# A two-layer attention and feed-forward kernel: row maxima of the scores read one bank at a time, all jobs placed anew

### Which function is being tuned?

```python
# x: 16 x 512 x 128 float32; 16 heads of 8; two layers, attn_a + ffn, then attn_b + ffn
def attn(x, qkv_w, qkv_b, out_w, out_b):
    qkv = x @ qkv_w + qkv_b
    q, k, v = jnp.split(qkv, 3, axis=-1)      # each to 16 heads of 8
    q, k = apply_rotary(q), apply_rotary(k)
    scores = jnp.einsum('bhqd,bhkd->bhqk', q, k) * HEAD_DIM ** (-0.5)
    weights = jax.nn.softmax(scores, axis=-1)
    attn = jnp.einsum('bhqk,bhkd->bhqd', weights, v)
    return merge_heads(attn) @ out_w + out_b
def ffn(x):
    h = layernorm(x) * ln_gamma + ln_beta
    y = jax.nn.silu(h @ dequant(fc1_q, fc1_scales) + fc1_bias)
    return x + 0.5 * (y @ dequant(fc2_q, fc2_scales) + fc2_bias)
x = x + attn(layernorm(x), *attn_a); x = x + ffn(x)
x = x + attn(layernorm(x), *attn_b); x = x + ffn(x)
```

### Which lines change?

`JOINED` becomes False. The two score matmuls of a `max` job then write two banks that are taken from the ring of four one by one, each signals by itself, and VectorE takes each bank's maxima in a reduction of its own over 512 elements: 256 reductions in place of 128. The number of banks, the matmuls, `ACT_RING` and `PBUF` stay. The code for both forms is in the kernel already (it is printed above); only the switch and the table `PLACES` differ. The table gets new sort keys for almost every job on all engines: among others most of the rotary steps and the first stores of the parts move against each other and against the feed-forward weights' preparation, the weights of the second layer are loaded later, and `exp`, `pv` and the dense jobs of the last half stand in another order. The `max` jobs keep their places to within 0.05.

```diff
-JOINED, VEC_BANKS, ACT_RING, PBUF = True, 4, 3, 12
+JOINED, VEC_BANKS, ACT_RING, PBUF = False, 4, 3, 12
 ...
 PLACES = {
-    ('warm_up',): (-64.15, -29.82),
+    ('warm_up',): (-64.15, -29.81),
-    ('ln_stat',): (-298.08, -85.58, -27.31, -27.27, 45.28, 57.07, 73.33, 89.13),
+    ('ln_stat',): (-152.48, -152.47, -31.88, -31.87, 46.10, 56.95, 76.95, 92.94),
-    ('x_t',): (-63.92, -63.91, 0.67, 1.93, 51.16, 59.96, 80.02, 93.17),
+    ('x_t',): (-88.42, -82.45, 1.35, 1.36, 52.19, 59.75, 80.58, 95.76),
-    ('swap',): (-320.02, -12.91, 3.41, 14.06, 51.78, 62.00, 84.61, 96.68),
+    ('swap',): (-147.99, -145.11, 3.02, 13.07, 52.68, 60.61, 83.95, 97.51),
-    ('rope',): (-53.67, -47.57, -21.12, -9.85, 52.91, 63.68, 84.15, 97.77),
+    ('rope',): (-109.63, -77.45, -14.69, -8.08, 52.73, 60.22, 85.57, 101.57),
-    ('rope_sum',): (-37.77, -34.62, -18.71, 17.78, 53.05, 62.84, 86.23, 101.11),
+    ('rope_sum',): (-86.12, -70.40, -10.83, 14.79, 53.15, 61.33, 91.51, 101.81),
-    ('first_parts',): (-298.04,),
+    ('first_parts',): (-288.12,),
-    ('stack',): (-260.19, -259.71, -122.87),
+    ('stack',): (-169.51, -169.50, -68.18),
-    ('prepare',): (-106.24,),
+    ('prepare',): (-43.61,),
...
-    ('max',): (0.30, 1.30, 2.30, 3.30, 4.30, 5.30, 6.32, 7.30, 8.31, 9.30, 10.30, 11.32, 12.32, 13.30, 14.31, 15.30,
...
+    ('max',): (0.30, 1.31, 2.30, 3.30, 4.30, 5.30, 6.30, 7.30, 8.30, 9.30, 10.31, 11.30, 12.30, 13.30, 14.31, 15.34,
...
-    ('split_max',): (-22.83, -10.85, -10.52, -7.35, 1.43, 17.29, 18.51, 31.60, 38.25, 39.20, 42.86, 47.15, 50.11,
-        53.89, 60.77, 72.17, 80.39, 81.46, 87.16, 89.56, 92.84, 101.33, 106.12, 106.72, 112.36, 112.37, 124.15, 124.32,
-        125.92, 132.80, 144.75, 152.00),
+    ('split_max',): (-20.03, -18.53, -8.80, 0.65, 12.81, 16.50, 19.86, 28.21, 43.01, 43.77, 45.85, 47.13, 49.58, 56.69,
+        59.83, 70.47, 77.12, 81.10, 91.02, 92.31, 100.30, 100.59, 105.66, 105.67, 107.15, 116.44, 116.45, 126.60,
+        126.61, 128.47, 140.59, 140.60),
...
-    ('exp',): (8.81, 9.45, 11.41, 12.57, 15.23, 15.70, 16.21, 17.34, 18.46, 19.48, 20.32, 21.32, 22.43, 22.93, 24.31,
...
-        142.06, 143.72, 144.52, 145.65, 150.65, 154.99, 155.71),
+    ('exp',): (8.62, 11.25, 11.56, 13.06, 14.51, 15.33, 16.39, 17.30, 18.35, 19.67, 20.73, 21.91, 22.55, 23.42, 24.88,
...
+        140.38, 143.52, 146.84, 151.25, 157.18, 157.89, 174.45),
...
-        144.65, 148.36, 151.37, 155.70, 156.11, 156.12, 163.92, 163.93),
...
+        151.89, 157.33, 157.88, 172.03, 175.17, 177.34, 179.46, 179.47),
-    ('weights',): (-6.11, -2.96, 2.11, 2.12, 10.74),
+    ('weights',): (18.53, 18.54, 18.55, 21.97, 22.69),
-    ('x_biased',): (19.18, 42.92, 43.59, 44.19, 87.51, 123.23, 138.06, 188.31),
+    ('x_biased',): (10.47, 32.53, 59.48, 73.09, 78.72, 82.81, 164.76, 189.48),
-    ('out',): (31.61, 44.80, 60.93, 80.56, 105.48, 128.24, 140.84, 197.24),
+    ('out',): (30.48, 48.64, 60.51, 80.50, 105.54, 126.59, 144.99, 206.27),
-    ('ln_post',): (33.12, 49.42, 62.21, 82.67, 112.19, 131.69, 164.13, 206.12),
+    ('ln_post',): (35.65, 51.24, 61.64, 83.29, 106.85, 129.65, 177.16, 228.52),
-    ('h_t',): (39.02, 51.94, 64.66, 84.34, 110.64, 133.28, 166.47, 243.95),
+    ('h_t',): (39.15, 52.90, 65.92, 84.93, 110.20, 130.91, 196.41, 273.20),
-    ('fc1', 0): (40.92, 54.25, 70.84, 86.95, 113.16, 134.95, 174.79, 267.71),
+    ('fc1', 0): (41.79, 54.26, 67.69, 85.62, 112.75, 132.49, 210.66, 276.62),
-    ('silu', 0): (40.66, 53.75, 67.50, 86.96, 112.38, 135.03, 180.22, 269.46),
+    ('silu', 0): (41.88, 53.49, 64.55, 85.66, 112.96, 133.19, 220.71, 255.61),
-    ('fc2', 0): (43.83, 56.48, 73.02, 88.69, 127.90, 188.35, 223.90, 350.25),
+    ('fc2', 0): (45.71, 56.44, 73.02, 88.56, 123.27, 203.90, 267.22, 303.22),
-    ('fc2', 1): (44.79, 56.59, 73.07, 88.84, 129.17, 238.71, 317.99, 364.48),
+    ('fc2', 1): (45.82, 56.56, 73.40, 92.63, 131.19, 233.71, 302.15, 328.64),
-    ('layer_weights',): (-44.59,),
+    ('layer_weights',): (42.26,),
...
 }
```

More of the change, by code:

```diff
@@ L73 @@
 PLACES = {
-    ('warm_up',): (-64.15, -29.82),
-    ('ln_stat',): (-298.08, -85.58, -27.31, -27.27, 45.28, 57.07, 73.33, 89.13),
-    ('ln_in',): (-80.45, -76.06, -0.37, -0.36, 46.05, 59.62, 73.36, 90.96),
-    ('x_t',): (-63.92, -63.91, 0.67, 1.93, 51.16, 59.96, 80.02, 93.17),
-    ('pick_tables',): (-67.57,),
-    ('qk',): (-48.28, -47.54, 2.03, 3.38, 52.02, 61.82, 82.95, 96.17),
-    ('swap',): (-320.02, -12.91, 3.41, 14.06, 51.78, 62.00, 84.61, 96.68),
-    ('rope',): (-53.67, -47.57, -21.12, -9.85, 52.91, 63.68, 84.15, 97.77),
@@ L82 @@
-    ('rope_sum',): (-37.77, -34.62, -18.71, 17.78, 53.05, 62.84, 86.23, 101.11),
-    ('split_hi',): (-25.39, -22.26, 7.75, 21.66, 55.64, 67.84, 88.40, 99.54),
-    ('split_rest',): (-33.93, -33.92, -15.86, 12.64, 55.84, 64.24, 87.62, 102.17),
-    ('first_parts',): (-298.04,),
-    ('split_mid',): (-32.30, -29.46, 14.48, 26.62, 57.06, 65.03, 90.95, 101.19),
-    ('split_lo',): (-28.97, -28.76, -4.88, 17.49, 56.42, 68.89, 91.55, 105.56),
-    ('other_parts',): (-289.42,),
-    ('stack',): (-260.19, -259.71, -122.87),
@@ L90 @@
-    ('prepare',): (-106.24,),
-    ('pick', 1): (-10.76, -10.75),
-    ('pick', 0): (-16.07, -13.90),
-    ('max',): (0.30, 1.30, 2.30, 3.30, 4.30, 5.30, 6.32, 7.30, 8.31, 9.30, 10.30, 11.32, 12.32, 13.30, 14.31, 15.30,
[9 rows of a table removed]
-    ('split_max',): (-22.83, -10.85, -10.52, -7.35, 1.43, 17.29, 18.51, 31.60, 38.25, 39.20, 42.86, 47.15, 50.11,
-        53.89, 60.77, 72.17, 80.39, 81.46, 87.16, 89.56, 92.84, 101.33, 106.12, 106.72, 112.36, 112.37, 124.15, 124.32,
-        125.92, 132.80, 144.75, 152.00),
-    ('clear',): (-33.22, -32.65),
@@ L107 @@
-    ('max_t',): (4.77, 10.47, 14.30, 17.85, 21.51, 26.55, 28.54, 33.15, 38.42, 42.87, 46.04, 50.57, 55.00, 59.53,
-        61.28, 71.72, 79.54, 84.64, 89.20, 92.64, 99.00, 102.20, 104.76, 110.90, 115.26, 116.18, 121.75, 127.07,
-        129.25, 132.74, 135.88, 139.59),
-    ('exp',): (8.81, 9.45, 11.41, 12.57, 15.23, 15.70, 16.21, 17.34, 18.46, 19.48, 20.32, 21.32, 22.43, 22.93, 24.31,
[8 rows of a table removed]
-    ('constants',): (-112.74, -70.54),
[9 rows of a table removed]
-    ('part_out', 0): (None, None, -17.36, 23.10, 56.57, 62.32, 87.27, 101.55),
@@ L130 @@
-    ('weights',): (-6.11, -2.96, 2.11, 2.12, 10.74),
-    ('part_out', 1): (None, None, -12.48, 28.37, 59.29, 66.65, 91.77, 107.84),
-    ('part_out', 2): (None, None, 19.46, 28.40, 61.11, 70.90, 91.93, 107.85),
-    ('x_biased',): (19.18, 42.92, 43.59, 44.19, 87.51, 123.23, 138.06, 188.31),
-    ('low_stack',): (None, 24.29, 61.37, 97.04),
-    ('o_copy',): (27.14, 41.35, 59.04, 78.18, 101.84, 119.55, 134.13, 162.97),
-    ('o_t',): (27.75, 42.90, 59.57, 79.71, 103.09, 125.29, 136.25, 171.67),
@@ L137 @@
-    ('high_stack', 0): (None, 28.51, 77.54, 108.61),
-    ('attn_t',): (29.02, 43.95, 60.52, 80.36, 104.13, 127.69, 139.11, 187.88),
-    ('high_stack', 1): (None, 28.92, 78.74, 114.54),
-    ('out',): (31.61, 44.80, 60.93, 80.56, 105.48, 128.24, 140.84, 197.24),
-    ('high_stack', 2): (None, 39.37, 80.68, 118.99),
-    ('post_stat',): (31.65, 48.64, 60.97, 80.72, 106.97, 128.63, 162.42, 203.09),
-    ('ln_post',): (33.12, 49.42, 62.21, 82.67, 112.19, 131.69, 164.13, 206.12),
-    ('x2_base',): (39.33, 48.94, 72.71, 84.07, 122.29, 146.13, 187.93, 333.94),
@@ L145 @@
-    ('h_t',): (39.02, 51.94, 64.66, 84.34, 110.64, 133.28, 166.47, 243.95),
-    ('fc1', 0): (40.92, 54.25, 70.84, 86.95, 113.16, 134.95, 174.79, 267.71),
-    ('silu', 0): (40.66, 53.75, 67.50, 86.96, 112.38, 135.03, 180.22, 269.46),
-    ('fc1', 1): (41.00, 55.61, 72.63, 87.06, 120.92, 170.20, 234.41, 291.86),
-    ('silu', 1): (40.75, 55.95, 69.58, 88.08, 120.42, 177.39, 226.53, 300.44),
-    ('fc2', 0): (43.83, 56.48, 73.02, 88.69, 127.90, 188.35, 223.90, 350.25),
-    ('fc2', 1): (44.79, 56.59, 73.07, 88.84, 129.17, 238.71, 317.99, 364.48),
@@ L152 @@
-    ('layer_weights',): (-44.59,),
+    ('warm_up',): (-64.15, -29.81),
+    ('ln_stat',): (-152.48, -152.47, -31.88, -31.87, 46.10, 56.95, 76.95, 92.94),
+    ('ln_in',): (-152.19, -152.18, -8.22, -6.36, 47.92, 59.37, 80.24, 95.03),
+    ('x_t',): (-88.42, -82.45, 1.35, 1.36, 52.19, 59.75, 80.58, 95.76),
+    ('pick_tables',): (-110.95,),
+    ('qk',): (-30.59, -30.58, 1.78, 2.87, 52.54, 60.48, 83.27, 98.14),
+    ('swap',): (-147.99, -145.11, 3.02, 13.07, 52.68, 60.61, 83.95, 97.51),
+    ('rope',): (-109.63, -77.45, -14.69, -8.08, 52.73, 60.22, 85.57, 101.57),
@@ new lines @@
+    ('rope_sum',): (-86.12, -70.40, -10.83, 14.79, 53.15, 61.33, 91.51, 101.81),
+    ('split_hi',): (-29.38, -23.84, 12.32, 16.57, 54.64, 62.35, 89.62, 101.33),
+    ('split_rest',): (-41.20, -40.97, -2.29, 6.22, 55.86, 63.61, 92.58, 103.69),
+    ('first_parts',): (-288.12,),
+    ('split_mid',): (-32.15, -32.14, 17.22, 19.50, 56.89, 62.81, 92.77, 101.56),
+    ('split_lo',): (-32.00, -31.99, 1.41, 10.63, 58.03, 66.17, 95.63, 104.60),
+    ('other_parts',): (-190.07,),
```

(44 more changed lines are left out.)

### What does the profiler show before the change?

The page is one execution under the profiler, slowest core; times in us unless marked ns, Lnnn a source line. Parts: engine busy times, 40 slices in busy tenths (PEclk is TensorE's granted clock), DMA queues, the critical chain, the costliest instruction groups (busy, mean ns, idle before and its releaser), DMA issues.

```text
span 263.1 us, 6471 instructions; the slowest of 8 cores (259.6 to 263.1 us)
## 1 busy us (share of the span) xinstructions
PE 236.4 (90%) x2352; PEld 120.3 (46%) x2352; DVE 210.2 (80%) x323; ACT 188.3 (72%) x369; POOL 128.8 (49%) x278
## 2 busy tenths in 40 slices
PE   0898688999998999997999999899899999997996
PEld 0644422334435635743463554344343554542686
DVE  3499799979998997998469999999999788762163
ACT  1624267798887788877856767887988888989631
POOL 4102635884335479666563597182626114426242
PEclk9999955999999999999999999999999999999999
DMA  5525746337302000125530303546003000000001
GB/s 123 140 74 144 227 131 178 107 94 212 81 4 83 1 4 2 33 83 153 161 105 1 82 2 92 156 106 169 10 1 86 4 1 24 5 1 4 1 13 50
DMA packets 32231, 19.40 MB, mean 74 GB/s; under 512 B 1732, under 2 KB 31560, under 8 KB 32200
## 3 DMA queue, kind: packets, MB, share of 16 engines
q1 hardware_dynamic: 32008, 18.92, 26.5%
q10 hardware_dynamic: 192, 0.07, 0.1%
HBM read 11.05 MB, written 7.67 MB: 71 GB/s over the span
## 4 chain that ended last, share of the span: by engine, by line
PE 63%; DVE 14%; issue 6%; ACT 5%; POOL 5%; DMA 5%; SPq 1%; ACTq 0%; POOLq 0%; DVEq 0%
PE o_bank L707 19%; PE act_bank L688 12%; PE vec_bank L675 11%; DVE neg_max L951 8%; PE vec_bank L832 5%; PE act_bank L823 4%; ACT probs L848 4%; PE act_bank L646 2%; PE vec_bank L774 2%; DMA qk_stack<-qk_dram 2%; DMA qk_dram<-parts 2%; DMA x_all<-in_x 1%; PE vec_bank L805 1%; PE act_bank L774 1%; PE act_bank L818 1%
## 5 line engine op out<-in xcount | busy, mean ns | idle before, releaser
L848 ACT ACTIVATE probs<-act_bank 128x512 f32<-128x512 f32 x256 | 139.1, 596 | 29.8 <-PE act_bank L688 20.9
L951 DVE TENSOR_REDUCE neg_max<-vec_bank 128x2 f32<-128x1024 f32 x128 | 150.9, 1215 | 8.8 <-PE vec_bank L675 8.2
L707 PE MATMUL o_bank<-probs,v_sb 128*32 128x256 f32 x1024 | 75.8, 390 | 0.0
L688 PE MATMUL act_bank<-qk_stack 64*128 64x256 bf16 x512 | 52.0, 279 | 6.6 <-ACT probs L848 5.3
L675 PE MATMUL vec_bank<-qk_stack 64*128 64x512 bf16 x256 | 51.7, 403 | 5.0 <-DVE neg_max L951 2.8
L688 PEld LDWEIGHTS act_bank<-qk_stack 64*128 64x128 bf16 x512 | 19.8, 95 | 35.1 <-ACT probs L848 24.4
L707 PEld LDWEIGHTS o_bank<-probs,v_sb 128*32 128x32 f32 x1024 | 23.9, 109 | 25.9 <-issue 13.3
L1153 POOL CAST max_parts<-neg_max 128x8 bf16<-128x8 f32 x32 | 6.1, 191 | 60.1 <-DVE neg_max L951 59.8
L675 PEld LDWEIGHTS vec_bank<-qk_stack 64*128 64x128 bf16 x256 | 12.5, 94 | 38.2 <-issue 20.1
L1000 DVE SCALAR_TENSOR_TENSOR act_sb<-fc_t,act_bank 128x512 f32<-128x512 f32 x16 | 11.0, 686 | 10.3 <-ACT fc_t L921 10.2
L823 PEld LDWEIGHTS act_bank<-hT,ints 128*128 128x128 f32 x128 | 16.8, 192 | 1.3 <-ACT hT L915 0.8
(11 more groups left out here) (100 smaller groups left out, 276.8 us busy)
## 6 DMA issues: line engine op xcount, KB each, us to landing
qk_stack<-qk_dram SPq DMA_DIRECT2D x10, 512.0 KB, 5.2
qk_dram<-parts SPq DMA_DIRECT2D x20, 192.0 KB, 2.4
qk_stack<-qk_dram SPq DMA_DIRECT2D x4, 384.0 KB, 3.7
qk_dram<-parts SPq DMA_DIRECT2D x12, 128.0 KB, 2.2
qk_dram<-parts SPq DMA_DIRECT2D x3, 288.0 KB, 4.3
rows_sb<-in_row_t SPq DMA_DIRECT2D x1, 704.0 KB
trig<-in_trig_t SPq DMA_DIRECT2D x2, 256.0 KB, 5.0
qk_stack<-qk_dram SPq DMA_DIRECT2D x2, 256.0 KB, 4.8
```

Source lines behind the costliest of these rows:

```text
L688: mm = nc.tensor.matmul(banks[s][:, a * HT:(a + 1) * HT], k_stack[item % 2][rows, 2 * g + a, kc * P:(kc + 1) * P], q_stack[item % 2][rows, ...
L707: mm = nc.tensor.matmul(o_bank[32 * j:32 * j + 32, HT * pair:HT * pair + HT], v_sb[item % 2][:, kc, col:col + VCOLS], probs[:, e % PBUF, s ...
L848: nc.scalar.activation(probs[:, u % PBUF, s].rearrange("p a n -> p (a n)"), act_bank[n % ACT_RING][:, :], ACT.Exp, scale=SCALE).then_inc(a ...
L951: nc.vector.tensor_reduce(neg_max[:, n % 2, qt, :, a], vec_bank[:, first:first + 2, :], AX_X, ALU.max, negate=True).then_inc(vec_read, 1)
```

### How long did it take before?

| | us |
|---|---|
| time, median of 3 runs | 265.52 (264.68 to 266.24) |
| the profiled execution's own time | 264.89 |
| its span, slowest core | 263.1 (all cores: 259.6 to 263.1) |
| TensorE matmul busy | 236.4 (90%) |
| VectorE busy | 210.2 (80%) |
| ScalarE busy | 188.3 (72%) |
| GpSimd busy | 128.8 (49%) |
| chain that ended last | TensorE 63%, VectorE 14%, issue 6%, ScalarE 5%, GpSimd 5%, DMA 5% |

### What did the forecast say?

TensorE was taken as busiest, VectorE close behind: 14 to 18.6 us more VectorE work, partly absorbed by idle time, adds 5 us; start and end count zero. Forecast 270.5 us, 1.9% slower, range 262.5 to 278 us.

### Did it help?

The kernel needs nearly the same time, 0.39% less.

The changed kernel takes 264.14 us (median of 21 runs) and the kernel before, timed beside it, 264.91 us: ratio 0.9961, 95% interval 0.9945 to 0.9978. That is 0.4% faster, where 1.9% slower was forecast. Some executions of these kernels took several per cent longer with a lower granted clock on part of the cores; medians are over all executions, ratios leave those out.

What follows compares the result with a forecast made beforehand.

Steps and rivals of the forecast that it cites:

- the forecast's 5: Stretch with maxima, 23.9 to 234.7 us: predicted lengthening by the split, 5 us, taken between 3 and 9 us.
- A pair of single reductions costs 145 ns more; VectorE gets 14 to 18.6 us more: VectorE's maxima: 1360 ns a pair split against 1215 joined, 18.6 us over 128 pairs, about 14 with more overlap.
- VectorE's idle time takes up most of the addition, and 5 us stay: Stretch with maxima: VectorE's 25.3 us of idle time only partly shrinks, so the stretch takes 5 us longer.
- two assumed idle times: VectorE in the stretch with maxima: 12 us idle left gives 3 us longer, 18 us left gives 9 us longer.
- The finer release of banks can relieve TensorE's 9.9 us and VectorE's 6.6 us of waits, with little of it gained: Between score matmuls and maxima: banks freed after one reduction relieve at most TensorE's 9.9 us and VectorE's 6.6 us of waits.
- Start and end are reordered; I count it zero: Start and end of the kernel: reordering couldn't be sized from rows, counted as zero with some microseconds of spread.
- The strongest way to the other side: TensorE stays bound, new order fills VectorE's idle time, finer release saves 3 us: 262.5 us; faster by over 0.5%, chance 0.20.
- the stretch with maxima: The part from 23.9 to 234.7 us holding all maxima, 210.8 us; TensorE's matmuls busy 197.3, VectorE 185.5.

### Why the forecast of a slower kernel was wrong

**The cause of the outcome.** Each half of the change costs time alone; together they gain. VectorE's additional work by the split is cheap, 1.4 us of time and not the forecast's 5, and the new order, which the forecast counted as zero, gives back more than that, but only where each bank is taken and signalled by itself. The split alone, with the old order, made the kernel 0.5% slower (267.02 us beside 265.70). The new order alone, with joined reductions, made it 1.85% slower (270.90 us). Both together made it 0.4% faster (ratio of its time to that of the kernel before 0.9961; all ratios here are to the kernel before). So the split costs 1.4 us with the old order, and with the new one it saves the step from 1.0185 to 0.9961, 2.2% or 5.9 us. Seen from the other side, the new order saves 0.9% (1.0052 to 0.9961, 2.4 us) once the reductions are split, and that pays for the split. From the forecast's 5 us, 3.6 go by the true price of the split and 2.4 by the new order, which leaves 1 us faster; the ratio of 0.9961 is 1.0 us.

**"A pair of single reductions costs 145 ns more; VectorE gets 14 to 18.6 us more": wrong, and the mis-sized term of the sum.** The reductions measured 7.7 us more (158.6 us in place of 150.9), and VectorE as a whole 7.1 us more with the old order and 4.7 us with the new one, as there the scalings of the two norms took 3.0 us less. The recorded durations, 684 ns for a single reduction and 1215 ns for a joined one, hold a part that overlaps with the next one: single reductions start 0.60 us apart, joined ones 1.12 us apart, 0.07 us more for a pair. The trace of before held this: its joined reductions started 1.12 us apart and were recorded with 1.23. The forecast saw an overlap of 4.6 us over 128 reductions, 36 ns each, but allowed at most about another 4.6 us; the overlap grew to 16.5 us, 64 ns each for 256. The Trainium skill, "Vector Engine (DVE) Microarchitecture Reference", section "Measured stream behaviour on trn2", gives a fixed cost of about 75 ns for an instruction after overlap, which makes, as an estimate, 9.6 us for 128 more; the traces' 7.7 us lie near it.

**"VectorE's idle time takes up most of the addition, and 5 us stay": right as a step.** The 5 us were a pick between the 3 and 9 us of two assumed idle times, so that they came out so close is partly luck. With a memset behind each joined reduction, which made VectorE 17.3 us busier, the kernel before took 5.1 us longer. At that rate the split's 7.1 us (217.3 in place of 210.2 with the old order) make 2.1 us; 1.4 us were measured, and 1.6 us when the reductions were split and the banks still handled in pairs. The size forecast for VectorE was the error, not what such a size would do to the time.

**"The finer release of banks can relieve TensorE's 9.9 us and VectorE's 6.6 us of waits, with little of it gained": right for the old order, wrong for the new one.** With the old order, taking and signalling single banks made no difference that was measured (1.0052 with it, 1.0060 with pairs of banks). With the new order it did: with both banks of a pair signalled together the kernel stood at 1.0099, with each by itself at 0.9961, 1.4% or 3.7 us. That run held back both the start of the first reduction and the return of the first bank, so the gain is that of the two together. The waits named didn't shrink (TensorE 15.6 us behind reductions in place of 9.9, VectorE 7.2 in place of 6.6), so they were no measure of this gain; what shrank is TensorE's idle time ahead of the same weight loads that the profile puts down to no other engine, from 18.8 to 8.9 us.

**"Start and end are reordered; I count it zero": wrong, and the larger miss in kind.** The order isn't a term by itself; it decides what the form of the banks is worth. A joined pair needs two adjacent banks of four without a wrap. By the new order 18 pairs must skip a bank for that and 9 must wait for the use just ahead of theirs, where it was 9 and 2 by the old order. VectorE then waited 16.8 us for scores in place of 8.2. With every use taking two banks, so that nothing is skipped, the joined form with the new order stood at 1.0076 in place of 1.0185: taking the skips away is worth 1.1%, 2.9 us, less what the wider uses cost. Single banks never skip, and a pair whose second bank was last used by the first half of an earlier pair can start behind that pair's first reduction, where banks signalled in pairs make it wait for the second; the program has 17 pairs of that kind by the new order and 11 by the old. That these pairs make the 1.4% is argued from the program and not shown by a run.

**The strongest way to the other side** was said to be that TensorE stays the bound and the new order and finer release save 3 us, for 262.5 us. The direction came so, with a smaller sum, 264.14 us, and only in part by these ways: VectorE's idle time in the stretch fell from 25.3 to 20.0 us, but the waits that the finer release was to shorten grew. TensorE's matmuls are busy for 90% of the span before and after, and the stretch with maxima is 210.0 us in place of 210.8, the end behind it 27.4 in place of 28.4.

**Left open.** Which of the moved jobs give the 2.4 us that the new order saves with split reductions wasn't tried. VectorE is 2.4 us less busy by it (214.9 in place of 217.3), which at 0.3 us of time for each is, as an estimate, 0.7 of them. TensorE's granted clock is another part: from 24 to 60 us it was 0.81 on the slowest core in the trace before and 0.86 in the one after. It isn't the whole. On cores with a granted clock of 0.980 or 0.981 over the span, the mean span was 260.2 us in the changed kernel (85 spans), 263.2 us with the split and the old order (17) and 262.1 us in the kernel before run beside that one (59). The changed kernel was timed in another session, and the kernel before moved by 0.4 us between two sessions. Of the joined form's loss with the new order, 0.8% stays once the skips are gone; a part can be the price of the wider uses.

### What carries over to other kernels?

Price the splitting of an instruction by the distance from start to start in a run of neighbours, or by the group's busy time over its count, not by the recorded duration: here 0.60 and 1.12 us from start to start beside 0.68 and 1.23 recorded. Where a ring of buffers has uses of different widths, count the skips and the distance to the use that each one waits for under both orders; a new order can turn a double buffer into a single one at some places. The two effects of a switch and a new order need not add up, so try each half alone: here +0.5% and +1.85% gave -0.4%.

### What did the runs show of the hardware?

- Reductions of 128x512 float32 out of different banks follow each other at 0.60 us though each is recorded with 0.68 us; with 128x1024 it is 1.12 beside 1.23. The part that overlaps is 0.08 and 0.11 us, so the share that is hidden is larger for the shorter one.
- The overlap reaches across kinds of instructions: a memset recorded with 0.22 us had the next instruction start about 0.14 us after it. Ahead of the memset there was hardly any: a joined reduction recorded with 1.16 us had its memset start after 1.15 us. So 128 memsets of 218 ns, 27.9 us in all, left VectorE only 17.3 us busier.
- VectorE, busy for 80% of the span, took 17.3 us more work for 5.1 us of time while TensorE's matmuls were the busiest with 90%.
